# Weighing of gathered rows dealt to phases by counted rows, and key tiles found one at a time

**Profile.** How to read it: one execution, slowest core, us unless ns; L and a number is a source line. 1 busy time by engine, 2 the same in 40 slices (tenths; PEclk the granted TensorE clock), 3 DMA queues, 4 the chain that set the end, 5 groups by cost and what they waited for, 6 DMA issues and landing times. The chain is left out here.

```text
span 2551.7 us, 36968 instructions
## 1 busy us (share of the span) xinstructions
PE 1402.6 (55%) x13732; PEld 985.9 (39%) x13732; DVE 1361.3 (53%) x3704; ACT 718.4 (28%) x1434; POOL 1114.4 (44%) x1157
## 2 busy tenths in 40 slices
PE   2765435417615631554244456544497686685588
PEld 1653223304413421343133345433397432363444
DVE  2772442583582374234844864431664787476644
ACT  2542222313322312233213002321100285253322
POOL 3210057457777777777777877772100000000000
PEclk9896556557556655656556665555699589755589
DMA  5300012112212111211121112110000000000000
GB/s 192 133 2 9 1 36 54 32 36 54 54 48 53 53 51 50 54 52 52 50 84 50 41 47 52 51 51 21 1 1 1 0 1 12 30 2 1 1 1 5
DMA packets 42312, 96.62 MB, mean 38 GB/s; under 512 B 20206, under 2 KB 22959, under 8 KB 40730
## 3 DMA queue, kind: packets, MB, share of 16 engines
q0 software_dynamic: 33280, 68.22, 10.1%
q1 hardware_dynamic: 5432, 23.82, 2.5%
q10 hardware_dynamic: 3425, 2.27, 0.3%
HBM read 93.97 MB, written 0.27 MB: 37 GB/s over the span
## 5 line engine op out<-in xcount | busy, mean ns | idle before, releaser
L329 POOL DMA_INDIRECT beside_got<-in_f_table,beside_idxT x1040 | 1047.1, 1007 | 479.0 <-issue 316.3
L355 PE MATMUL beside_sums<-beside_got,beside_spread 128*8 128x128 f32 x2080 | 112.0, 386 | 360.4 <-DMA beside_got<-in_f_table,beside_idxT 359.1
L355 PEld LDWEIGHTS beside_sums<-beside_got,beside_spread 128*8 128x8 f32 x2080 | 69.0, 119 | 388.9 <-issue 372.6
L370 ACT COPY beside_held<-beside_sums 128x512 f32<-128x512 f32 x65 | 38.1, 586 | 437.0 <-PE beside_sums L355 435.5
L1520 PE MATMUL f_edges_c<-f_edges_hot 128*104 128x260 bf16 x960 | 111.7, 280 | 30.3 <-DVE f_edges_hot L1570 30.0
L1520 PEld LDWEIGHTS f_edges_c<-f_edges_hot 128*104 128x104 bf16 x960 | 110.1, 130 | 31.9 <-DVE f_edges_hot L1570 30.7
L1726 PE MATMUL f_gat_banks<-f_gat_z,f_gat_hp 104*32 104x260 f32 x320 | 78.3, 401 | 19.0 <-DVE f_gat_z L1816 19.0
L190 POOL MEMSET f_top_tri<- 65x16 f32 (+1 forms) x2 | 0.3, 128 | 195.2 <-POOLq L2267 185.4
L124 POOL MEMSET f_ln_eps<- 128x1 f32 x3 | 0.3, 98 | 182.8 <-POOLq L2439 86.7
L641 DVE TENSOR_TENSOR f_z<-f_s,tower_causal 65x520 f32<-65x520 f32 x16 | 11.1, 695 | 123.9 <-PE f_s L503 123.9
L346 PE MATMUL beside_sums<-tower_ident,beside_held 128*128 128x128 f32 x260 | 62.0, 383 | 26.1 <-ACT beside_held L370 24.6
(11 more groups left out here) (520 smaller groups left out, 3800.5 us busy)
## 6 DMA issues: line engine op xcount, KB each, us to landing
beside_got<-in_f_table,beside_idxT POOLq DMA_INDIRECT x1040
images<-in_x SPq DMA_DIRECT2D x8, 2048.0 KB
w_f_w<-in_f_w SPq DMA_DIRECT2D x1, 1536.0 KB
beside_src<-in_f_src SPq DMA_DIRECT2D x1, 1024.0 KB
beside_dst<-in_f_dst SPq DMA_DIRECT2D x1, 1024.0 KB
w_tok_wv<-in_tok_wv SPq DMA_DIRECT2D x1, 512.0 KB
w_a_wkv<-in_a_wkv ACTq DMA_DIRECT2D x1, 512.0 KB
w_f_keys<-in_f_keys ACTq DMA_DIRECT2D x1, 512.0 KB, 3.3
```

The source lines that it names most:

```text
L329: pool.indirect_dma_start(out=self.got[:, n % RING * UNIT + k, :], out_offset=None, in_=self.table, in_offset=bass.IndirectOffsetOnAxis(ap ...
L355: mm = self.nc.tensor.matmul(self.sums[at:at + 8, k // 4, :], self.spread[:, (n * UNIT + k) % (SLOTS * TP), :], self.got[:, n % RING * UNI ...
L370: self.nc.scalar.copy(self.held[:, :, :], self.sums[:, :, :]).then_inc(self.kept, 1)
```

**Starting point.**

| what | value |
|---|---|
| time, median of 3 (lowest to highest) | 2554.28 us (2553.15 to 2556.26) |
| the profiled execution: its own time, its span | 2553.47 us, 2551.7 us |
| TensorE matmuls busy (PE) | 1402.6 us, 55% |
| VectorE busy (DVE) | 1361.3 us, 53% |
| ScalarE busy (ACT) | 718.4 us, 28% |
| GpSimd busy (POOL) | 1114.4 us, 44% |
| granted TensorE clock, mean | 0.662 |

**Reference program.**

```python
def _pk(x, Wq_pk, pk_keys):
    b, n, _ = x.shape
    q = (x @ Wq_pk).reshape(b, n, P, HEADS, DIM_KEY).transpose(2, 0, 1, 3, 4)
    sim = jnp.einsum('pbnhd,pkhd->pbnhk', q, pk_keys)
    scores, idx = jax.lax.top_k(sim, PK_TOPK)
    idx0 = idx[0]
    idx1 = idx[1] * NUM_KEYS
    ...
    final_scores, pk_idx = jax.lax.top_k(score, FINAL_TOPK)
    final_indices = jnp.take_along_axis(index, pk_idx, axis=-1)
    final_scores = jax.nn.softmax(final_scores, axis=-1)
    return (final_scores, final_indices)
...
k = jnp.einsum('bnhk,bnhkd->bnhd', kv_scores, keys_table[ind])
v = jnp.einsum('bnhk,bnhkd->bnhd', kv_scores, values_table[ind])
...
h = h + _L0_attn_ref(_layernorm(h, axis=-1), ...)
h = h + _L0_ffn_ref(_layernorm(h, axis=-1), ...)
h = h + _L1_attn_ref(_layernorm(h, axis=-1), ...)
h = h + _L1_ffn_ref(_layernorm(h, axis=-1), ...)    # the keys
h = h + _L2_attn_ref(_layernorm(h, axis=-1), ...)
h = h + _L2_ffn_ref(_layernorm(h, axis=-1), ...)    # the graph of edges
```

**Change tried.**

`weigh` now also returns without doing anything when the unit is not yet due. How many units are due is set ahead of each phase by `meanwhile(rows)`: the rows counted so far plus half of the rows written for this phase, in whole units. A catch-up makes all units due. The first tile is followed by a part of two images (before: four), the groups behind it are images 4 to 7, 8 to 11 and 12 to 15 (before: 2 to 5, 6 to 9, 10 to 13 and 14 to 15), and each tile of keys is found in a phase of its own (before: in pairs, but for the first).

```diff
@@ -305,7 +305,7 @@
         self.turned, self.saved = nc.alloc_semaphore("keys_turned"), nc.alloc_semaphore("keys_kv_saved")
         self.index_ready, self.spread_ready = nc.alloc_semaphore("keys_index_ready"), nc.alloc_semaphore("keys_spread_ready")
         self.given = self.done = 0
-        self.units = 0
+        self.units = self.due = self.rows = 0
 
     def signals(self):
         return [self.weighed, self.kept, self.turned, self.saved, self.index_ready, self.spread_ready] + self.gathered
@@ -313,6 +313,12 @@
     def slot(self, t):
 
         return t % SLOTS * TP, -(-(t - SLOTS + 1) * TP // UNIT) if t >= SLOTS else 0
+
+    def meanwhile(self, rows):
+
+        if self.units:
+            self.due = (self.rows + rows // 2) // UNIT
+            self.rows += rows
 
     def scored(self, tiles):
 
@@ -337,7 +343,7 @@
     def weigh(self, pe):
 
         n, second = divmod(self.given, 2)
-        if n >= self.units:
+        if n >= self.units or n >= self.due:
             return
         self.given += 1
         if second:
@@ -378,6 +384,7 @@
 
     with phase(nc, tag) as (s, sb, ps):
         count = keys.left(images)
+        keys.due, keys.rows = UNITS, max(keys.rows, images * N)
 
         @on(nc.tensor)
         def _(pe):
@@ -2351,28 +2358,43 @@
 
             def before_keys(first, end):
                 g, images = first, range(first, end)
+                far = end - first > 2
+                keys.meanwhile(5 if far else 3)
                 norm_group(nc, f"a0_ln{g}", h, x, images, ones, eps_col, keys)
+                keys.meanwhile(26 if far else 15)
                 linear_group(nc, f"a0_{g}", x_tall, h, wa["a0_wq"], wa["a0_wkv"], wa["a0_wo"], wa["a0_bo"][:, 0:1], dots, eps_col, images, (1, 1, 0, 1), keys)
+                keys.meanwhile(5 if far else 3)
                 norm_group(nc, f"f0_ln{g}", h, x, images, ones, eps_col, keys)
+                keys.meanwhile(7 if far else 5)
                 gates_group(nc, f"f0_top{g}", wT[0:E], ident, tri[:, :, :], images, x_tall, w["f0_gw"][:, :], w["f0_gb"][:, :], keys)
+                keys.meanwhile(14 if far else 9)
                 experts_group(nc, f"f0_{g}", x_tall, h, wT_tall, pick_tall, gated, images, keys, [w["f0_sW1"][:, :]] + each("f0_eW1"), [w["f0_sb"][0:D, 0:1]] + column("f0_eb1"),
                               [w["f0_sW2"][:, :]] + each("f0_eW2"), [w["f0_sb"][:, 1:2]] + column("f0_eb2"),
                               [w["f0_sW3"][:, :]] + each("f0_eW3"), w["f0_sb"][0:D, 2:3], w["f0_eb3"][:, :])
+                keys.meanwhile(5 if far else 3)
                 norm_group(nc, f"a1_ln{g}", h, x, images, ones, eps_col, keys, low=x_low)
+                keys.meanwhile(25 if far else 16)
                 attention_rows(nc, f"a1_{g}", x_tall, h, w["a1_wqk"], w["a1_wv"], w["a1_wo"], ident, images, a1_keys, (1, 1, 0, 1), keys, heads=8, hp=32, scale=32.0 ** -0.5,
                                bias=alibi[:, :, :].rearrange("n (b r) c -> n b r c", b=2), bo=w["a1_bo"][:, 0:1])
+                keys.meanwhile(5 if far else 3)
                 norm_group(nc, f"f1_ln{g}", h, x, images, ones, eps_col, keys, low=x_low)
 
-            def find_keys(first, end):
-                best_keys(nc, f"f1_keys{first}", x_tall, w1["f1_wqpk"], w1["f1_keys"], ident, own, head_col, count, range(first, end), keys)
+            def find_keys(tile):
+                keys.meanwhile(37)
+                best_keys(nc, f"f1_keys{tile}", x_tall, w1["f1_wqpk"], w1["f1_keys"], ident, own, head_col, count, range(tile, tile + 1), keys)
 
             def after_keys(first, end):
                 g, images = first, range(first, end)
+                far = end - first > 2
+                keys.meanwhile(33 if far else 19)
                 attention_rows(nc, f"f1_{g}", x_tall, h, w1["f1_wq"], None, w1["f1_wo"], ident, images, None, (1, 1, 1, 1), keys, heads=8, hp=64, scale=64.0 ** -0.5, kv=kv,
                                bias=causal[:, :].unsqueeze(1).unsqueeze(1).to_broadcast([N, 2, 4, N]))
+                keys.meanwhile(5 if far else 3)
                 norm_group(nc, f"a2_ln{g}", h, x, images, ones, eps_col, keys, low=x_low)
+                keys.meanwhile(29 if far else 19)
                 attention_rows(nc, f"a2_{g}", x_tall, h, w2["a2_wqk"], w2["a2_wv"], w2["a2_wo"], ident, images, a2_keys, (1, 1, 0, 1), keys, heads=8, hp=32, scale=8.0 ** -0.5, keys=128,
                                bo=w2["a2_bo"][:, 0:1], bias=window[:, :].unsqueeze(1).unsqueeze(1).to_broadcast([N, 2, 4, 128]))
+                keys.meanwhile(5 if far else 3)
                 norm_group(nc, f"f2_ln{g}", h, x, images, ones, eps_col, keys)
 
             center_values(nc, "a0_center", wa["a0_wkv"])
@@ -2380,22 +2402,27 @@
             nc.tensor.wait_ge(keys_loaded, 16)
             keys.clear(nc.tensor)
             before_keys(0, 2)
-            find_keys(0, 1)
-            before_keys(2, 6)
-            find_keys(1, 3)
-            before_keys(6, 10)
-            find_keys(3, 5)
-            before_keys(10, 14)
-            find_keys(5, 7)
-            before_keys(14, 16)
+            find_keys(0)
+            keys.rows = 0
+            before_keys(2, 4)
+            find_keys(1)
+            before_keys(4, 8)
+            find_keys(2)
+            find_keys(3)
+            before_keys(8, 12)
+            find_keys(4)
+            find_keys(5)
+            before_keys(12, 16)
             catch_up(nc, "keys_to4", keys, 4)
             after_keys(0, 4)
-            find_keys(7, 9)
+            for tile in (6, 7, 8):
+                find_keys(tile)
             src, dst = bsb("src", list(key.shape), I32), bsb("dst", list(key.shape), I32)
             nc.sync.dma_start(src[:, :], dram["f2_src"].rearrange("(p l) -> p l", p=128)).then_inc(edges, 16)
             nc.sync.dma_start(dst[:, :], dram["f2_dst"].rearrange("(p l) -> p l", p=128)).then_inc(edges, 16)
             catch_up(nc, "keys_to8", keys, 8)
             after_keys(4, 8)
+            keys.meanwhile(108)
             edge_histogram(nc, "f2_hist", src, dst, edges, digit[:, :], zero[:, :], ident, key, hist, keys)
             catch_up(nc, "keys_to12", keys, 12)
             after_keys(8, 12)
```

**Forecast.** GpSimd's gathers were taken to bound the kernel between 338.2 and 1744.5 us. Removing the 43.8 us wait and adding 15 us at the third tile gave −29 us: 2,525 us, range 2,504 to 2,556.

**Effect.** The edit saved 1.7% of the run time.

| | before | after |
|---|---|---|
| time, median of 4 runs each, side by side | 2555.27 us | 2510.81 us (2509.61 to 2515.17) |
| ratio of the two | | 0.9834, 95% interval 0.9821 to 0.9846 |
| span of the profiled execution | 2551.7 us | 2508.4 us |
| PE, DVE, ACT, POOL busy | 1402.6, 1361.3, 718.4, 1114.4 us | 1440.6, 1361.8, 718.0, 1114.6 us |

The kernel became 44.5 us faster. No engine has less work: VectorE, ScalarE and GpSimd are busy as long as before. TensorE is busy 38.0 us longer, at a mean granted clock of 0.649 instead of 0.662; the kernel became faster although this clock was lower. What moved is GpSimd's train of gathers. The next lines answer to the earlier trace rows; they are the source view of the gather and the weighing's wait in the kernel after.

A forecast was written before the change was run, and what follows sets the result against it.

The forecast's parts named there:

- What bounds this part: From 338.2 to 1744.5 us GpSimd's 1,040 gathers bound the kernel, not TensorE; they take 1,300 us at least.
- The wait for the second tile goes: GpSimd's 43.8 us wait for the second key tile's indices vanishes; they come near 465 us, before rows end at 483 us.
- A new wait of 15 us for the third tile: Third tile's indices come near 654 us, after rows run out near 628 us; GpSimd waits an estimated 15 us.
- the bound of 26 us: Most that GpSimd could newly wait for the third tile's indices, with 189 us taken for four images and one tile.
- fewer stalls: At the third tile, fewer stalls lower the new wait from at most 26 us to an estimated 15 us.
- Finding tiles singly costs only slack: At later tiles, finding keys singly loses overlap, but within slack; no time was added to the sum.
- The way to a slower kernel: Counted rows lag gathers, GpSimd waits repeatedly for weighing, phases set the pace: about 2,590 us; chance of slower 0.19.
- the ring: Four units; if counted rows lag the real gathers by more, GpSimd waits for weighing again and again.

**Why the prediction was right on the mechanism and too small by a new wait that did not come.**

The main cause of the gain is that GpSimd no longer waits 43.8 us for the indices of the second key tile. GpSimd issues 1,040 gathers one after another, and the end of the kernel hangs on the last of them: in six kernels the train took 1,359 to 1,366 us plus its waits for indices, and 805 to 809 us followed it. The forecast was 2,525 us, 29 us less than before: the wait of 43.8 us gone, and a new one of 15 us for the third tile. The kernel took 2510.81 us, 44.5 us less than before.

- **What bounds this part: right.** The forecast said that the gathers bound it and that TensorE's waits for gathered rows are mostly room. With the dealing ended after the third tile, TensorE waited 60.5 us more for rows and the kernel took 2510.97 us against 2510.81 us.
- **The wait for the second tile goes: right.** It was forecast that two images and one tile, with some weighing, bring the indices near 465 us, ahead of 483 us when the first tile's rows run out. They came at 460.2 us, and GpSimd did not wait.
- **A new wait of 15 us for the third tile: this is the term that was mis-sized; it measured 0.** The forecast let four images and one tile take the 189 us that they had needed in the kernel before, weighing and waits included. That made the third tile's indices at most 26 us late, and an estimate brought this down to 15 us. In those 189 us TensorE had waited 29.3 us for gathered rows (the line stands below this list), and in the changed kernel, from 460 to 621 us, it waits for none: the dealing took all of it away. The same amount of work took 620.6 − 460.2 = 160.4 us there, about 189 − 29, and the indices came 12.6 us ahead of the first gather that needs them. With the dealing and the old order of groups, where the images are the same as before, it took 501.8 − 341.1 = 160.7 us. Put in full, the 29.3 us turn the bound of 26 us into no wait, and the sum is −43.8 us, within a microsecond of the measured change.
- **What each part of the change gives: seen only in part.** The forecast named the waits for rows ahead of the second and third tiles' indices as the ones that count. But in its sum the smaller part behind the first tile alone brings the second tile's indices in time, and the dealing ("fewer stalls") has a share at the third tile only. The dealing is the larger part. With the dealing and the old order the kernel took 2523.51 us, 31.9 us less than before, with 14.5 us of wait left. With the new order and no dealing it took 2569.99 us, slower than before: TensorE stood for rows ahead of the phases that find the keys, and GpSimd then waited 23.8 us for the second tile and 39.0 us for the third. The new order is worth its 12.7 us only together with the dealing.
- **Finding tiles singly costs only slack: right.** With tiles found in pairs again the kernel took 2510.38 us.
- **The way to a slower kernel, counted rows that lag the gathers by more than the ring: did not happen.** In the changed kernel the idle time of GpSimd between two gathers was nowhere longer than some 0.3 us, its usual time between two.

The wait of 29.3 us, from the waits of TensorE between 338 and 527 us in the kernel before:

```profile
PE beside_sums L355 <- DMA beside_got<-in_f_table,beside_idxT: 29.3, 4, 16.7
```

TensorE still waits 188.5 us for rows, more than half of it near the end of the train: the bound is still the gathers. In the waits of TensorE over the last 305 us of the train, 1400 to 1705 us, the changed kernel has

```profile
PE beside_sums L361 <- DMA beside_got<-in_f_table,beside_idxT: 108.4, 10, 16.3
```

against 75.7 us in the last 305 us of the train before. TensorE waits less early on and longer at the end, for the same rows.

**What to carry to other kernels.**

When one engine works through a long serial queue, write down when each batch of its input must be there, and compare that with when the producers deliver it: only a late batch costs time, and each microsecond of lateness costs one. Waits of a producer on that same queue's output are harmless in most places, but ahead of the next batch of input they close a loop, in which the consumer waits for the producer and the producer for the consumer; take them out there first. When a phase is to be timed from an old trace, subtract the waits that the change removes before using its length as a bound.

**What the runs showed of the hardware.**

Gathers are not all alike: the median is 0.944 us and the mean 1.007 us, which makes 1047.3 − 1040 × 0.944 = 65.5 us of lengthening in the changed kernel, and 1047.1 − 1040 × 0.944 = 65.3 us in the kernel before. Some of it lies where VectorE prepares the edge histogram. The timeline of GpSimd and then of VectorE, changed kernel:

```profile
1312.24 0.94 POOL L335 DMA_INDIRECT beside_got<-in_f_table,beside_idxT  x1 [0.30 <-issue]
...
1314.74 2.29 POOL L335 DMA_INDIRECT beside_got<-in_f_table,beside_idxT  x1 [0.30 <-issue]
1317.33 2.22 POOL L335 DMA_INDIRECT beside_got<-in_f_table,beside_idxT  x1 [0.30 <-issue]
...
1326.66 2.02 POOL L335 DMA_INDIRECT beside_got<-in_f_table,beside_idxT  x1 [0.30 <-issue]
```

```profile
1311.87 1.73 DVE L1222 COPY f_hist_digit_of<-beside_digit 128x1518 bf16<-128x1518 bf16 x1
...
1314.41 1.23 DVE L1227 CAST f_hist_srcf<-beside_src 128x2048 f32<-128x2048 int32 x1
1315.68 1.23 DVE L1228 CAST tower_key<-beside_dst 128x2048 f32<-128x2048 int32 x1
...
1325.57 2.29 DVE L1236 SCALAR_TENSOR_TENSOR beside_src<-tower_key,beside_src 128x2048 f32<-128x2048 f32 x1
```

Beside casts that ran at 2048 elements in 1.23 us, and beside an operation of two inputs of 2.29 us, a gather took 2.0 to 2.3 us; beside a copy at half that rate, 1518 elements in 1.73 us, it took its usual 0.94 us. Three gathers in a row beside the casts and other operations of 1.23 us ended 0.12 us behind the end of such an operation (the first at 1317.03 us, behind 1316.91 us), and beside the operations of 2.29 us the gathers start 2.33 us apart, as these operations do. The Trainium skill, page "GPSIMD Engine Reference", section "1. Specifications", says that GpSimd's interfaces to SBUF are shared with VectorE, with contention when VectorE has two inputs in SBUF or runs in a two-port mode. The trace agrees for the two inputs, with 2.02 us against 0.94 us; which mode the casts ran in no run here shows. This did not make the difference between the kernels, since the lengthening is the same in both, and no run here tried to take it away.
